# Splitting five and six probability blocks into near-equal groups in a causal attention kernel

## The chip, the core and the metric

The kernel runs on one core of one Trainium2 chip. The metric is device time in microseconds (us) of one launch. Of the core's engines TensorE (PE, with PEld its weight loads), VectorE (DVE), ScalarE (ACT) and GpSimd (POOL) compute; SyncE (SP) starts most of the DMAs.

## The reference, cut to what matters

The input x is 2 x 1024 x 256. Two attention layers and two mixture-of-experts layers follow one another, each added to x. Both attention layers have 16 query heads of width 64, one key and value head that all share, a causal mask and one extra "null" key. Layer 0 adds a relative-position bias, layer 1 a given bias:

```
sim  = einsum('bhid,bjd->bhij', q, k) + bias
sim  = where(causal_mask, neg, sim)
attn = softmax(sim)
out  = einsum('bhij,bjd->bhid', attn, v)
x    = x + layernorm(out @ Wo, g_out)
```

The experts (gate, up, down, top two of eight) come after and have nothing to do with the change.

## The kernel before, in words

**Steps.** A step is one attention layer, one tile of 128 query rows, one batch entry and one head. Four heads of one batch entry make a unit, eight units make a tile, eight tiles a layer: 2 x 8 x 8 x 4 = 512 steps. Because of the causal mask, tile t (0 to 7) needs nk = t + 1 blocks of 128 keys. Inside a unit the text calls the steps a, b, c and d (k = 0 to 3 in the code).

**What a step does.** PE computes the scores (L1593, L1594). DVE adds the bias and takes the row maximum (`biased`, L1197). ACT takes the exponential (`probs`, L790). PE then turns the probabilities block by block (128 x 128, through `ident`, recorded at L1715) into a PSUM bank `tp`; ACT copies the bank to half precision (`p_hi`, L889); DVE subtracts that copy from the bank, which gives the remainder (`p_lo`, L1296); PE multiplies both with the values (`op`, L1394 to L1396, the function `pv`).

**Groups.** A bank holds four blocks, so a step's blocks are handled in groups of up to four, and the class `Plan` (L54) lists them: `(step, first block, blocks)`. One group means one batch of transposes, one `p_hi`, one `p_lo` and one batch of value products. Steps of up to four blocks have one group, all others two. There are two banks, taken in turn (`tp[gi % 2]`, gi being the number of the group over the whole kernel), so where each step has two groups the first group of every step lies in the same bank. `p_hi` and `p_lo` have four buffers each.

**Order.** Each engine's program is written out by hand, step by step (n is the step). PE (L1556 on): scores of step n + 3; in step a the output projection, in step b the next query projection, in step d the transposes of the queries (L1617); then per group the transposes of step n and the value products of step n - 1, with small jobs after the first group, among them in step c the transposes of the unit's output (L1687). ACT (L767 on): `probs` of n + 1, then in step a `y_s` (L804), in step b `q_n` (L824, and in layer 0 `q_sq`, L822), in step d `q_b` and `q_a` (L811, L815); then `p_hi` for each group of n, in step c `ot_hi` (L869) after the first. DVE (L1146 on): in step b `o_raw` and `r_den` (L1173, L1176); `biased` of n + 2; in step d the lower half of `q_a` (L1229); then `p_lo` for each group of n, in step c `ot_lo` (L1279) after the first; then small jobs of some units (the output norm's statistics L1354, `q_ss` L1322, sums for the null key L1120 and L1123). Before a batch of transposes PE waits until the `p_lo` that last read this bank is done:

```
if gi >= 2:
    pe.wait_ge(s["p_lo"], gi - 1)
for jj in range(nb):
    last = te.transpose(tp[gi % 2][:, jj * P:(jj + 1) * P], ...
```

The functions that the diff touches and what calls them:

Of the kernel before, what the change touches and what calls it, by code (L numbers as in the profile page):

```python
# [53 lines left out]
class Plan:  # L54
# [5 lines left out]
    def __init__(self):  # L60
        self.steps = STEPS * UNITS * HU
        self.groups = []
        self.first_group = []
        for n in range(self.steps):
            self.first_group.append(len(self.groups))
            nk = self.tile(n) + 1
            for j in range(0, nk, 4):
                self.groups.append((n, j, min(4, nk - j)))
        self.first_group.append(len(self.groups))

    def tile(self, n):
# [1685 lines left out]
```

How the kernel before makes its waits and increments, by code:

```python
        def load_job(eng, jn):  # L360
            if jn >= 2:
                eng.wait_ge(job_done, job_end[jn - 2])
            if jn in (3, 6):
                eng.wait_ge(s["wnk"], jn // 3)
            for src, at_, (c, n_) in jobs[jn][0]:
                eng.dma_start(stage[:, jn % 2, at_:at_ + c * n_].rearrange("p (c n) -> p c n", c=c),
                              src).then_inc(s_stage[jn % 2], 16)
# [1 line left out]
        def write_table(eng, r):  # L369
            c0 = (TILES - 2 - 2 * r) * P
            w = 2 * P if r else TAB - c0
            if r == 0:
                eng.wait_ge(setup["pad"], 1)
            eng.wait_ge(setup["tab"], r + 1)
            eng.dma_start(table[:, c0:c0 + w], tab[:, c0:c0 + w]).then_inc(table_in, 16)
# [1 line left out]
        def load_bias(eng, g):  # L377
            step, hg = g // HG, g % HG
            layer, t = step // TILES, step % TILES
            w = P * (t + 1)
            if g >= 2:
                eng.wait_ge(s["biased"], UNITS // HG * HU * (g - 1))
            if layer == 0:
                if g % (2 * HG) == 0:
                    eng.wait_ge(table_in, 16 * (g // (2 * HG) + 1))
                src = bass.AP(table.tensor, hg * HU * TAB + (TILES - 1 - t) * P, [[1, P], [TAB, HU], [1, w]])
            else:
                src = a["fside_16xSxS_0"][hg * HU:(hg + 1) * HU, t * P:(t + 1) * P, 0:w]\
                    .rearrange("h p j -> p h j")
            eng.dma_start(bias[:, g % 2, :, 0:w], src).then_inc(s_bias[g % 2], 16)
```

## Time and profile before

| what | value |
|---|---|
| median of 3 runs | 1670.32 us (1668.46 to 1671.62) |
| the profiled execution | 1670.46 us, span 1668.7 us |
| mean granted TensorE clock | 0.973 of full speed |
| busy over the span | PE 87%, DVE 85%, ACT 73%, POOL 46% |
| `p_lo` (L1296) | 411.9 us in 768 instructions |
| `p_hi` (L889) | 366.6 us in 768 instructions |

The profile shows one execution. A row of the view by lines gives an instruction's line, engine, operation, output and inputs, shape and count, then the busy time in us, the mean of one in ns, and after the second bar the idle time of the engine in front of it with what ended that. The view of stretches gives the busy time of each engine between two times. The timeline lists instructions by start and duration.

### The profile page before, as it was taken

How to read it: one execution, taken by the hardware profiler on the slowest of the kernel's cores; microseconds unless marked ns; L12 is line 12 of the kernel's file. 1: busy time of each engine (PE TensorE's matmuls, PEld its weight loads, DVE VectorE, ACT ScalarE, POOL GpSimd, SP SyncE). 2: the span in 40 equal slices, each digit the busy share in tenths (PEclk: the TensorE clock that was granted, in tenths of full speed). 3: DMA queues.
4: the chain of work that ended last, by engine and by line, in shares of the span. 5: the costliest groups of instructions: out<-in, count | busy, mean ns of one | idle time of the engine just before them, and what ended most of it. 6: DMA issues, size and time to landing. Idle time of an engine off the chain costs nothing.

```text
span 1668.7 us, 44657 instructions
## 1 busy us (share of the span) xinstructions
PE 1449.0 (87%) x15551; PEld 1064.1 (64%) x15551; DVE 1410.1 (85%) x3562; ACT 1215.3 (73%) x3085; POOL 761.5 (46%) x1526
## 2 busy tenths in 40 slices
PE   3667777888999999977778888999999989999998
PEld 2445555666677777765666666777777756666665
DVE  5567777889999999977788888899999979888886
ACT  3667878887889999987888888999999823333332
POOL 5857767453444344456554332323222266632222
PEclk8679999999999999999999999999999999999999
DMA  4001221112212222111222112222214001000000
GB/s 149 21 27 51 62 68 52 59 65 71 77 52 78 90 102 79 59 46 37 63 75 77 59 65 71 77 83 90 83 66 153 2 1 45 1 1 1 14 14 26
DMA packets 50753, 96.45 MB, mean 58 GB/s; under 512 B 3732, under 2 KB 27364, under 8 KB 50532
## 3 DMA queue, kind: packets, MB, share of 16 engines
q1 hardware_dynamic: 47988, 92.65, 16.9%
q8 instruction: 128, 2.10, 0.5%
q10 hardware_dynamic: 2544, 0.94, 0.2%
q14 instruction: 93, 0.76, 0.2%
HBM read 91.41 MB, written 2.17 MB: 56 GB/s over the span
## 4 chain that ended last, share of the span: by engine, by line
PE 49%; DVE 20%; ACT 12%; issue 10%; POOL 3%; DVEq 0%; ACTq 0%; POOLq 0%
PE tp L1715 8%; DVE biased L1197 7%; DVE p_lo L1296 6%; ACT p_hi L889 5%; PE sc L1394 4%; PE sc L1593 4%; PE sc L1396 4%; PE sc L1395 4%; PE sc L1594 3%; ACT q_b L811 3%; PE op L1394 2%; ACT probs L790 2%; PE tp L1394 2%; PE tp L1396 2%; PE tp L1395 2%
## 5 line engine op out<-in xcount | busy, mean ns | idle before, releaser
L1296 DVE TENSOR_TENSOR p_lo<-tp,p_hi 128x512 f16<-128x512 f32 (+3 forms) x768 | 411.9, 554 | 109.7 <-ACT p_hi L889 102.6
L790 ACT ACTIVATE probs<-biased,neg_max 128x256 f32<-128x256 f32 (+7 forms) x512 | 395.7, 773 | 16.4 <-DVE neg_max L1197 15.2
L1715 PE MATMUL tp<-ident,probs 128*128 128x128 f32 x2304 | 391.0, 279 | 16.2 <-DVE p_lo L1296 13.7
L889 ACT ACTIVATE p_hi<-tp 128x512 f16<-128x512 f32 (+3 forms) x768 | 366.6, 491 | 29.4 <-PE tp L1715 19.5
L1394 PE MATMUL op<-v_s,p_hi 128*128 128x64 f16 x2304 | 285.6, 194 | 47.8 <-DVE p_lo L1296 31.7
L1593 PE MATMUL sc<-k_a,q_a 128*128 128x512 f16 (+3 forms) x768 | 255.2, 332 | 81.1 <-DVE neg_max L1197 73.5
L1715 PEld LDWEIGHTS tp<-ident,probs 128*128 128x128 f32 x2304 | 268.9, 142 | 51.9 <-issue 34.4
L1396 PE MATMUL op<-v_s,p_lo 128*128 128x64 f16 x2304 | 284.5, 194 | 0.0
L1395 PE MATMUL op<-v_s,p_hi 128*128 128x64 f16 x2304 | 284.5, 194 | 0.0
L1394 PEld LDWEIGHTS op<-v_s,p_hi 128*128 128x128 f16 x2304 | 216.6, 99 | 77.2 <-DVE p_lo L1296 53.2
L1594 PE MATMUL sc<-k_b,q_b 128*128 128x512 f16 (+3 forms) x768 | 243.2, 330 | 0.0
L1395 PEld LDWEIGHTS op<-v_s,p_hi 128*128 128x128 f16 x2304 | 210.8, 99 | 7.9
L1396 PEld LDWEIGHTS op<-v_s,p_lo 128*128 128x128 f16 x2304 | 211.0, 99 | 0.0
L1197 DVE CUSTOM_DVE_ANT_0 biased<-sc,bias,null_t 128x128 f32<-128x128 f32 (+7 forms) x256 | 205.8, 804 | 1.7 <-issue 0.4
L1197 DVE CUSTOM_DVE_ANT_0 biased<-sc,bias,neg_null 128x128 f32<-128x128 f32 (+7 forms) x256 | 205.6, 803 | 1.3
L610 POOL TENSOR_TENSOR denom<-rows,p_null 128x4 f32<-128x4 f32 x128 | 25.6, 200 | 331.9 <-ACT p_null L898 331.9
L534 POOL TENSOR_TENSOR p_lo<-probs,p_hi 128x512 f16<-128x512 f32 x80 | 92.5, 1156 | 175.6 <-ACT p_hi L765 175.6
L1593 PEld LDWEIGHTS sc<-k_a,q_a 128*128 128x128 f16 x768 | 75.1, 98 | 151.6 <-DVE neg_max L1197 92.4
L765 ACT ACTIVATE p_hi<-probs 128x512 f16<-128x512 f32 x80 | 50.4, 630 | 130.9 <-DVE probs L1085 130.9
L578 POOL TENSOR_TENSOR o_n<-o_raw,r_den 128x256 f32<-128x256 f32 x128 | 78.5, 613 | 129.8 <-DVE o_raw L1173 129.1
L1229 DVE TENSOR_TENSOR q_a<-aux,q_b 64x256 f16<-64x256 f32 x256 | 108.2, 423 | 28.5 <-ACT q_b L811 21.1
L811 ACT ACTIVATE q_b<-aux 64x256 f16<-64x256 f32 x256 | 96.5, 377 | 26.1 <-PE aux L1617 20.1
(311 smaller groups left out, 3568.2 us busy)
## 6 DMA issues: line engine op xcount, KB each, us to landing
bias<-rel_table SPq DMA_DIRECT2D x4, 2048.0 KB, 8.4
bias<-in_fside_16xSxS SPq DMA_DIRECT2D x4, 2048.0 KB, 8.3
bias<-rel_table SPq DMA_DIRECT2D x4, 1792.0 KB, 8.2
bias<-in_fside_16xSxS SPq DMA_DIRECT2D x4, 1792.0 KB, 7.1
bias<-rel_table SPq DMA_DIRECT2D x4, 1536.0 KB, 6.8
bias<-in_fside_16xSxS SPq DMA_DIRECT2D x4, 1536.0 KB, 6.7
bias<-rel_table SPq DMA_DIRECT2D x4, 1280.0 KB, 5.7
bias<-in_fside_16xSxS SPq DMA_DIRECT2D x4, 1280.0 KB, 6.3
```

Source lines behind the costliest of these rows:

```text
L790: ac.activation(probs[:, i % 2, 0:w], biased[:, i % 2, 0:w], ACT.Exp, bias=neg_max[:, u % 2, i % HU:i % HU + 1], scale=-1.0, accum_out=row ...
L811: ac.activation(heads(q_b[0:DH, u % 2, :], e), first[e * DH:(e + 1) * DH, 0:UW].rearrange("p (c q) -> p c q", q=P), ACT.Copy)\
L889: ac.activation(p_hi[:, gi % 4, 0:nb * P], tp[gi % 2][:, 0:nb * P], ACT.Copy)\
L1197: ve.tensor_tensor_reduce(out=biased[:, i % 2, 0:w], in0=sc[i % 2][:, 0:w], in1=bias[:, g % 2, i % HU, 0:w], scale=-1.0, scalar=null_of(u) ...
L1229: ve.tensor_tensor(heads(q_a[DH:P, u % 2, :], e), first[e * DH:(e + 1) * DH, 0:UW].rearrange("p (c q) -> p c q", q=P), heads(q_b[0:DH, u % ...
L1296: ve.tensor_tensor(p_lo[:, gi % 4, 0:nb * P], tp[gi % 2][:, 0:nb * P], p_hi[:, gi % 4, 0:nb * P], ALU.subtract).then_inc(s["p_lo"], 1)
L1394: te.matmul(out_, l_hi, r_hi, start=first, stop=False)
L1395: te.matmul(out_, l_hi, r_lo, start=False, stop=False)
L1396: return te.matmul(out_, l_lo, r_hi, start=False, stop=last)
L1593: te.matmul(o_, q_a[:, u % 2, cols], k_a[layer][:, bt, c0:c0 + cw], start=True, stop=False)
L1594: last = te.matmul(o_, q_b[:, u % 2, cols], k_b[layer][:, bt, c0:c0 + cw], start=False, stop=True)
L1715: last = te.transpose(tp[gi % 2][:, jj * P:(jj + 1) * P], probs[:, n % 2, (j0 + jj) * P:(j0 + jj + 1) * P], ident[:, :])
```

## The change

The split of a step's blocks into groups. With nk up to four there is one group as before. Above that the first group has (nk + 1) // 2 blocks and the second the rest.

```
@@ class Plan
             nk = self.tile(n) + 1
-            for j in range(0, nk, 4):
-                self.groups.append((n, j, min(4, nk - j)))
+            first = nk if nk <= 4 else (nk + 1) // 2
+            self.groups.append((n, 0, first))
+            if first < nk:
+                self.groups.append((n, first, nk - first))
```

Everything else in the kernel reads the list.

## Rows read from the trace of the kernel before

**Rows 1.** Busy time by stretch: tiles 4 and 5 of each layer, tile 6 of layer 1

```profile
core 0: us, PE busy (x) PEld busy (x) DVE busy (x) ACT busy (x) POOL busy (x), PEclk, DMA share, GB/s
...
340.80:431.10 90.30, 75.90 (x914) 57.98 (x910) 81.25 (x212) 73.82 (x200) 41.47 (x91) 0.98 0.18 61
431.10:522.40 91.30, 83.16 (x1049) 64.35 (x1048) 83.25 (x197) 81.84 (x202) 41.10 (x91) 1.00 0.21 75
...
967.70:1050.00 82.30, 72.46 (x912) 56.16 (x912) 71.17 (x184) 71.14 (x188) 24.42 (x52) 1.00 0.19 68
1050.00:1136.90 86.90, 81.68 (x1045) 63.84 (x1046) 79.63 (x186) 79.52 (x190) 24.43 (x52) 1.00 0.22 78
1136.90:1228.90 92.00, 89.47 (x1173) 70.66 (x1173) 87.62 (x186) 85.58 (x190) 24.46 (x52) 1.00 0.24 85
```

**Rows 2.** The view by lines, shapes apart, in the tile 4 and 5 stretches, layer 0 first

```profile
L1296 DVE TENSOR_TENSOR p_lo<-tp,p_hi 128x512 f16<-128x512 f32 x32 | 22.1, 689 | 5.2 <-ACT p_hi L889 5.1
...
L1296 DVE TENSOR_TENSOR p_lo<-tp,p_hi 128x512 f16<-128x512 f32 x32 | 22.1, 689 | 5.4 <-ACT p_hi L889 5.1
...
L1296 DVE TENSOR_TENSOR p_lo<-tp,p_hi 128x512 f16<-128x512 f32 x33 | 22.8, 691 | 8.8 <-ACT p_hi L889 7.9
...
L1296 DVE TENSOR_TENSOR p_lo<-tp,p_hi 128x512 f16<-128x512 f32 x32 | 22.1, 690 | 5.7 <-ACT p_hi L889 5.3
```

**Rows 3.** The view by lines of the whole span, shapes apart: both evacuations by width

```profile
L1296 DVE TENSOR_TENSOR p_lo<-tp,p_hi 128x512 f16<-128x512 f32 x384 | 261.6, 689 | 55.4 <-ACT p_hi L889 50.9
L889 ACT ACTIVATE p_hi<-tp 128x512 f16<-128x512 f32 x384 | 227.6, 598 | 25.2 <-PE tp L1715 18.6
L1296 DVE TENSOR_TENSOR p_lo<-tp,p_hi 128x384 f16<-128x384 f32 x128 | 70.7, 552 | 18.6 <-ACT p_hi L889 17.9
L889 ACT ACTIVATE p_hi<-tp 128x384 f16<-128x384 f32 x128 | 62.8, 490 | 2.8 <-PE tp L1715 0.8
L1296 DVE TENSOR_TENSOR p_lo<-tp,p_hi 128x256 f16<-128x256 f32 x128 | 53.6, 418 | 16.6 <-ACT p_hi L889 16.0
L889 ACT ACTIVATE p_hi<-tp 128x256 f16<-128x256 f32 x128 | 49.1, 383 | 0.7
L1296 DVE TENSOR_TENSOR p_lo<-tp,p_hi 128x128 f16<-128x128 f32 x128 | 36.5, 285 | 19.1 <-ACT p_hi L889 17.7
L889 ACT ACTIVATE p_hi<-tp 128x128 f16<-128x128 f32 x128 | 35.5, 277 | 0.7 <-PE tp L1715 0.2
```

**Rows 4.** Timeline of DVE, one unit in tile 4 of layer 1

```profile
982.21 0.89 DVE L1296 TENSOR_TENSOR p_lo<-tp,p_hi 128x512 f16<-128x512 f32 x2 [0.40 <-ACT p_hi L889]
...
984.34 0.89 DVE L1296 TENSOR_TENSOR p_lo<-tp,p_hi 128x512 f16<-128x512 f32 x2 [0.44 <-ACT p_hi L889]
...
985.56 0.85 DVE L1197 CUSTOM_DVE_ANT_0 biased<-sc,bias,null_t 128x640 f32<-128x640 f32 x1
...
986.56 0.89 DVE L1296 TENSOR_TENSOR p_lo<-tp,p_hi 128x512 f16<-128x512 f32 x2
...
988.87 0.69 DVE L1296 TENSOR_TENSOR p_lo<-tp,p_hi 128x512 f16<-128x512 f32 x1
...
992.51 0.89 DVE L1296 TENSOR_TENSOR p_lo<-tp,p_hi 128x512 f16<-128x512 f32 x2 [0.40 <-ACT p_hi L889]
```

**Rows 5.** Timeline of PE in the same unit, and the page's row of the transposes

```profile
983.05 0.63 PE L1715 MATMUL tp<-ident,probs 128*128 128x128 f32 x4 [0.35 <-DVE p_lo L1296]
...
985.29 0.60 PE L1715 MATMUL tp<-ident,probs 128*128 128x128 f32 x4
...
L1715 PE MATMUL tp<-ident,probs 128*128 128x128 f32 x2304 | 391.0, 279 | 16.2 <-DVE p_lo L1296 13.7
```

**Rows 6.** Timeline of ACT in the same unit

```profile
981.58 0.77 ACT L889 ACTIVATE p_hi<-tp 128x512 f16<-128x512 f32 x2
...
983.14 0.38 ACT L804 ACTIVATE y_s<-aux 128x256 f32<-128x256 f32 x1
983.71 0.77 ACT L889 ACTIVATE p_hi<-tp 128x512 f16<-128x512 f32 x2 [0.19 <-PE tp L1715]
...
985.93 0.77 ACT L889 ACTIVATE p_hi<-tp 128x512 f16<-128x512 f32 x2
```

## The prediction

> **Which steps change.** Only steps of five and six blocks do. With seven, (7 + 1) // 2 = 4 and the rest 3, with eight 4 and 4: the old groups. Five and six are tiles 4 and 5, so of 512 steps 2 layers x 2 tiles x 32 = 128 change, and everything else keeps its program. The number of groups stays two a step, so banks, buffers and semaphore counts stay too.
>
> **What bounds the kernel there.** I read the view of stretches first, one stretch for each of the four tiles [rows 1]. No engine is full. In tile 4 of layer 1 DVE works 71.17 of 82.30 us (86%), ACT 71.14 and PE 72.46; in tile 5 of layer 1 DVE has 79.63 of 86.90 (92%), in layer 0 81.25 of 90.30 and 83.25 of 91.30 (90 and 91%). Tile 6 next to them comes to 87.62 of 92.00 (95%), so a step with two groups can be packed tighter than it is in tile 4. The granted clock is 0.98 to 1.00 of full speed in all of them, so nothing is to be had from it. Second, the view by lines tells where DVE's idle time is: in front of the first, 512 wide `p_lo` of a step, waiting for `p_hi`: 5.1, 5.1, 7.9 and 5.3 us in the four stretches, 23.4 together [rows 2]. Third, the timeline of one unit shows why [rows 4 to 6]. The first `p_lo` of step d starts at 982.21 and the one of step a at 984.34, 2.13 apart, and this is a closed loop through one bank: `p_lo` 0.69; 0.15 until PE may overwrite the bank (982.21 + 0.69 = 982.90, transposes at 983.05); 0.66 from the first transpose to `p_hi` at 983.71; `p_hi` 0.60; 0.03 to `p_lo`. The sum is 2.13. Each piece of it depends on the width of the **first** group alone. The second group lies in the other bank and runs in its shadow.
>
> **The change part by part.**
>
> *Work.* The durations are straight lines in the width [rows 3]. `p_lo`: 4 + 1 blocks take 689 + 285 = 974 ns, 3 + 2 take 552 + 418 = 970; 4 + 2 take 1107, 3 + 3 take 1104. `p_hi`: 598 + 277 = 875 against 490 + 383 = 873, and 981 against 980. Transposes and value products are the same in number. So the engines' work changes by under 4 ns a step, 0.5 us at most over 128 steps: taken as nothing. No DMA, SP or POOL instruction is added or moved; loads of the bias wait for `biased` as before and can only come earlier.
>
> *The first group.* It shrinks from 512 to 384 columns. `p_hi` becomes 598 - 490 = 0.11 us shorter, `p_lo` 689 - 552 = 0.14, and the transposes by one block. Four take 0.60 where one takes 0.28 [rows 5], so one more costs (0.60 - 0.28) / 3 = 0.11. The bank loop goes from 2.13 to 2.13 - 0.36 = 1.77.
>
> *The second group.* It grows by the same amounts. In the loop of its own bank 3 blocks need the 1.77 above at most, under today's 2.13, so it does not become the longer loop.
>
> *One unit of tile 4 in layer 1, walked through.* It lasts from 982.21 to 992.51, 10.30 us (the stretch gives 82.30 / 8 = 10.29), counted from step d to step d.
> - Step d: `p_hi` and `p_lo` are shorter by 0.11 and 0.14, so PE gets the bank 0.25 earlier, at 982.80.
> - From a to b PE has work without a gap (scores, projection): 983.05 to 985.29. This part keeps its 2.24, and step b's transposes come 0.25 earlier.
> - ACT in step a: `y_s` runs until 983.14 + 0.38 = 983.52, so `p_hi` can't gain the full 0.36; it starts at about 983.50 in place of 983.71. With its own 0.11, `p_lo` of step a comes at 984.02, 0.32 earlier.
> - Step b: the bank loop would give `p_lo` 0.25 + 0.11 + 0.11 = 0.47 earlier. DVE comes from `biased`, which ended at 985.56 + 0.85 = 986.41 and now ends 0.32 earlier, 986.09; add a few hundredths and `p_lo` starts at 986.12 in place of 986.56: 0.44 gained. DVE is late next.
> - Step c: in this unit DVE has the output norm's statistics between and arrives filled, still 0.44. In a unit without them the loop gives up to 0.36 more, 0.79.
> - Step c to d takes 988.87 to 992.51 = 3.64, through `ot_lo`, the query transposes, `q_b` and `q_a`. It holds one first `p_lo` and one first `p_hi`: 0.25 less.
>
> That is 0.69 here, less 0.11 that the start of the count had already moved: 0.58 for a unit with the norm, and 0.93 without, of which I take 0.85, since ACT (`probs`, then `q_b`) comes within a tenth of being late itself. Two units of a tile have the output norm, three carry the next tile's norm and keys and are as full as those: 5 x 0.58 + 3 x 0.85 = 5.4 us for the tile. This is 68% of the 7.9 us that DVE idles there for `p_hi` [rows 2].
>
> *The other three stretches.* They have 5.1, 5.1 and 5.3 us of the same idle time, and DVE is fuller (90 to 92%). I take 60%: 9.3 us. The bounds: none of it, if DVE and ACT fill the gap with other waits, and all of it, 15.5.
>
> **Sum.** 5.4 + 9.3 = 14.7 us less. The profiled execution took 1670.46 us (span 1668.7), 0.14 above the median shown: 1670.46 - 14.7 = 1655.8. The stretches would then have DVE at 92 to 96%, as tile 6 has today.
>
> **The rivals.**
>
> *Saturation.* DVE is so near full in tile 5 and layer 0 that shorter first groups only move its idle time about: a wait for scores, for `q_b` or for `ot_hi` takes the place of the one for `p_hi`. For it speaks that ACT in tile 5 is as busy as DVE (79.52 beside 79.63 [rows 1]); against it, that tile 6 reaches 95% with the same program. Then tile 4 of layer 1 gives its 5.4 and the rest a sixth of 15.5: 8.0 us, 1662.5. Between these two I leave it a chance of 0.18.
> The Trainium skill ("Perfetto Trace Analysis", section Optimizing Scalar/DVE Operations) says that larger operations help where the engine is saturated, and that breaking them up helps where it isn't but makes others wait. By its first half nothing would come from the stretches whose DVE is counted as full, which is this rival; no row here says at which share that begins.
>
> *All of it.* The whole 23.4 us of waiting goes: 1647.1. The loop's 0.36 is as large as the gaps of 0.40 and 0.44 in [rows 4], which speaks for it; the filled unit above speaks against it.
>
> *No change.* The gap closes, but what sets the end of a unit is the chain of 3.64 from step c to d and PE's 2.24 from a to b, which the first group hardly touches, and each step gained is waited away there. Then at most step d's two pieces remain, 0.25 a unit less what ACT takes back, under 3 us: 1668 to 1670. Against it: both lie in series with the loop, as the walk shows.
>
> *Slower: the second group is late.* Its `p_hi` and its transposes grow by 0.11 each, and DVE asks for it 0.14 earlier. Today the pair of `p_hi` ends 0.77 after its start [rows 6], and DVE, which starts 0.63 after it and comes free 0.89 - 0.29 = 0.60 later [rows 3, 4], asks at 1.23: slack 0.46. Of that 0.36 is used up in tile 4; in tile 5, whose second group is already one block wider, 0.35 - 0.36 leaves nothing. If PE puts the second batch later still (it stands behind value products, in step c behind the output's transposes too), DVE waits there in place of the first group. From 14.7 / 128 = 0.115 us a step on this eats the gain; at 0.15 in all 128 steps it costs 19.2 and the kernel takes 1670.46 - 14.7 + 19.2 = 1675. Against it: in most steps DVE comes to the first `p_lo` later than `p_hi` is ready, which gives slack back.
>
> *Not what it says.* If the seven-block steps changed as well this would show in the counts; by the formula they don't, and I give it no chance.
>
> **How the numbers follow.** A measurement of this kernel can tell about 0.2%, 3.3 us, from no change. Forecast (1651.5 to 1660) 0.58; all of it 0.08; saturation 0.18; these three are faster, 0.84. No change 0.10. Slower 0.06. The range from 1648 to 1667 leaves out about half of the second case and the last two, some 2 in 10.
>
> **What would show it.** In the profile after: `p_lo` with 256 instructions of 512 columns in place of 384, and 320 of 384 columns in place of 128; the totals of `p_lo` and `p_hi` (411.9 and 366.6 us) the same within 1 us; tile 4 of layer 1 at about 77 us and tile 5 at about 84, in layer 0 about 87 and 88; tiles 0 to 3, 6 and 7 unchanged; from step d to a 1.8 to 1.95 in place of 2.13; DVE's idle time in front of the first `p_lo` down to some 8 us in the four stretches. I am wrong if the first `p_lo` still starts 2.13 apart, if idle time of like size stands in front of the second, 256 or 384 wide, `p_lo`, or if these gaps close and the four stretches last as long as before.

## The result and the profile after

The kernel with the change took **1662.09 us** (median of four runs, 1659.40 to 1663.63), the kernel before 1670.33 beside it: ratio 0.9943 [0.9931, 0.9954]. A second series of the same kernel (e8, below) gave 0.9941 [0.9928, 0.9953]. So it is faster by 8.2 us (10.2 in the second series), where 14.7 were forecast. The execution shown here took 1661.22 us, span 1659.3.

The diff adds two lines, so all later lines move by two: `p_lo` is L1298, `p_hi` L891, the transposes L1717, the scores L1595 and L1596, `q_sq` and `q_n` L824 and L826, and the function `pv` L1396 to L1398.

The view of stretches, one row for each tile as in [rows 1]; here each stretch begins with the first `biased` of its tile:

```profile
core 0: us, PE busy (x) PEld busy (x) DVE busy (x) ACT busy (x) POOL busy (x), PEclk, DMA share, GB/s
343.53:432.45 88.92, 75.97 (x917) 58.11 (x914) 81.17 (x213) 74.81 (x200) 41.44 (x91) 0.98 0.18 64
432.45:522.18 89.73, 83.92 (x1052) 64.65 (x1051) 83.09 (x197) 81.19 (x203) 41.10 (x91) 1.00 0.21 75
...
966.55:1045.06 78.51, 73.04 (x913) 56.63 (x913) 71.01 (x183) 71.28 (x187) 24.44 (x52) 1.00 0.20 72
1045.06:1129.38 84.32, 81.40 (x1045) 64.60 (x1046) 79.66 (x185) 77.57 (x190) 24.42 (x52) 1.00 0.22 80
1129.38:1221.11 91.73, 89.42 (x1172) 70.61 (x1171) 87.49 (x186) 85.58 (x190) 24.49 (x52) 1.00 0.23 85
```

Cut at the same instruction, the four changed stretches of the kernel before last 90.34, 91.21, 82.27 and 86.88 us, 350.70 together. Now they sum to 341.47: 1.42, 1.48, 3.76 and 2.56 less, **9.2** together. DVE has the same work in them and is at 91, 93, 90 and 94%. A stretch begins with a `biased`, which DVE does two steps ahead, so it holds the last two steps of the tile before and lacks two of its own. Some of tile 5's gain therefore stands in the stretch of tile 6, whose own steps are as before: 0.26 us in each layer (97.24 to 96.98 and 91.98 to 91.72), 9.7 in all. Tiles 3 and 7 have not changed; tiles 0 to 2 vary by up to 2.7 us between profiles of code that is equal there.

`p_lo` by width, whole span (the answer to [rows 3]):

```profile
L1298 DVE TENSOR_TENSOR p_lo<-tp,p_hi 128x384 f16<-128x384 f32 x320 | 174.0, 553 | 34.1 <-ACT p_hi L891 29.7
L1298 DVE TENSOR_TENSOR p_lo<-tp,p_hi 128x512 f16<-128x512 f32 x256 | 173.1, 687 | 31.1 <-ACT p_hi L891 28.4
L1298 DVE TENSOR_TENSOR p_lo<-tp,p_hi 128x256 f16<-128x256 f32 x128 | 53.5, 418 | 16.5 <-ACT p_hi L891 16.0
L1298 DVE TENSOR_TENSOR p_lo<-tp,p_hi 128x128 f16<-128x128 f32 x64 | 18.5, 289 | 19.3 <-ACT p_hi L891 17.8
```

128 instructions of 512 columns have become 384 wide, 64 of 128 columns have become 256 wide and 64 of 256 have become 384; the total is 412.2 us (411.9 before). `p_hi` comes to 367.9 (366.6 before). The work is the same, as forecast. The idle time in the rows of 256 and 128 columns (16.6 and 19.1 in [rows 3]) says little of the second groups, since these rows hold the only groups of tiles 0 and 1 too. Summed over the second groups of the four stretches alone, DVE's idle time in front of them was 0.00 us before and is 0.50 now.

The first `p_lo` of the steps, in the stretches of [rows 2] (tile 4 of layer 0, tile 5, then layer 1; the few 512 wide ones belong to the step in which a stretch begins or ends):

```profile
L1298 DVE TENSOR_TENSOR p_lo<-tp,p_hi 128x384 f16<-128x384 f32 x30 | 16.7, 555 | 3.3 <-ACT p_hi L891 2.7
L1298 DVE TENSOR_TENSOR p_lo<-tp,p_hi 128x512 f16<-128x512 f32 x2 | 1.4, 690 | 0.4 <-ACT p_hi L891 0.4
...
L1298 DVE TENSOR_TENSOR p_lo<-tp,p_hi 128x384 f16<-128x384 f32 x62 | 32.7, 552 | 3.9 <-ACT p_hi L891 3.3
...
L1298 DVE TENSOR_TENSOR p_lo<-tp,p_hi 128x384 f16<-128x384 f32 x30 | 16.7, 556 | 4.0 <-ACT p_hi L891 2.9
L1298 DVE TENSOR_TENSOR p_lo<-tp,p_hi 128x512 f16<-128x512 f32 x3 | 2.1, 690 | 1.2 <-ACT p_hi L891 1.2
...
L1298 DVE TENSOR_TENSOR p_lo<-tp,p_hi 128x384 f16<-128x384 f32 x62 | 33.1, 553 | 2.9 <-ACT p_hi L891 1.7
```

The idle time in front of them was 5.2 + 5.4 + 8.8 + 5.7 = 25.1 us [rows 2] and is 3.7 + 3.9 + 5.2 + 2.9 = 15.7 (tile 5's rows hold both groups). It fell by 9.4, about the whole gain, and not to the 8 us that were forecast. So something still holds DVE there, and the question is what.

The timeline of DVE, two units of tile 4 in layer 1, the first with the output norm as in [rows 4], steps d, a, b, c and d, and last step d of the next:

```profile
980.60 0.89 DVE L1298 TENSOR_TENSOR p_lo<-tp,p_hi 128x384 f16<-128x384 f32 x2 [0.16 <-ACT p_hi L891]
...
982.43 0.89 DVE L1298 TENSOR_TENSOR p_lo<-tp,p_hi 128x384 f16<-128x384 f32 x2
...
984.68 0.89 DVE L1298 TENSOR_TENSOR p_lo<-tp,p_hi 128x384 f16<-128x384 f32 x2 [0.17 <-ACT p_hi L891]
...
987.00 0.55 DVE L1298 TENSOR_TENSOR p_lo<-tp,p_hi 128x384 f16<-128x384 f32 x1
...
990.40 0.89 DVE L1298 TENSOR_TENSOR p_lo<-tp,p_hi 128x384 f16<-128x384 f32 x2 [0.16 <-ACT p_hi L891]
...
999.67 0.89 DVE L1298 TENSOR_TENSOR p_lo<-tp,p_hi 128x384 f16<-128x384 f32 x2 [0.30 <-ACT p_hi L891]
```

From d to a it is 982.43 - 980.60 = 1.83 in place of 2.13, and of DVE's wait of 0.44 in step a 0.14 is left (the timeline marks waits of more than 0.15 alone). From c to d it is 3.40 in place of 3.64. From a to b it is still 2.25, and the wait in step b has not shrunk: 0.13 in the unit of [rows 4], 0.17 here. The unit with the norm takes 9.80 (10.30 before), the one without it 999.67 - 990.40 = 9.27 (10.12 before).

Summed from the timeline over the eight units of all four stretches, DVE's idle time in front of the first `p_lo`, by step (us):

| step | before | after | e9 (projection ahead) |
|---|---|---|---|
| a | 7.07 | 2.44 | 2.20 |
| b | **6.51** | **6.19** | **1.13** |
| c | 1.77 | 0.19 | 0.19 |
| d | 8.93 | 5.11 | 4.85 |

Steps a, c and d gave 10.0 us. Step b gave 0.3. Here are PE, ACT and DVE from step a to step b in tile 4 of layer 0, in the timeline of the changed kernel:

```profile
348.29 0.49 PE L1717 MATMUL tp<-ident,probs 128*128 128x128 f32 x3
...
349.08 0.42 PE L1717 MATMUL tp<-ident,probs 128*128 128x128 f32 x2
349.61 0.38 PE L1595 MATMUL sc<-k_a,q_a 128*128 128x512 f16 x1
...
350.15 0.27 PE L1396 MATMUL aux<-wq,moe_w 128*128 128x256 f16 x1
...
350.81 0.49 PE L1717 MATMUL tp<-ident,probs 128*128 128x128 f32 x3
...
351.01 0.38 ACT L824 ACTIVATE q_sq<-aux 128x256 f32<-128x256 f32 x1 [0.28 <-PE aux L1398]
351.29 0.38 ACT L826 ACTIVATE q_n<-aux 128x256 f32<-128x256 f32 x1
351.55 0.77 ACT L891 ACTIVATE p_hi<-tp 128x384 f16<-128x384 f32 x2
...
349.38 0.08 DVE L1199 DVE_READ_ACCUMULATOR2_ANT neg_max<- 128x1 f32 x1
...
352.08 0.89 DVE L1298 TENSOR_TENSOR p_lo<-tp,p_hi 128x384 f16<-128x384 f32 x2 [0.47 <-ACT p_hi L891]
```

PE starts the scores of step b at 349.61, right after DVE's `neg_max` (349.38 + 0.08), which ends `biased` and releases the bank of the scores. The query projection stands behind the scores; ACT waits 0.28 us for it, makes `q_sq` and `q_n`, and only then `p_hi`. The transposes come at 350.81, 2.52 after those of step a. Up to the start of `p_hi` no part of this depends on how wide the first group is. The kernel before has the same wait in the same place:

```profile
346.87 0.38 PE L1593 MATMUL sc<-k_a,q_a 128*128 128x512 f16 x1 [0.22 <-DVE neg_max L1197]
```

### The profile page after: what moved, and what is told of

Read it like the earlier page. It is cut to its first block, busy times and chain, and to the rows that moved or that the text cites. A ratio compares the mean times of both kernels' runs of the same rounds, so it can differ in the third digit from the quotient of the medians.

```text
span 1659.3 us, 44657 instructions
## 1 busy us (share of the span) xinstructions
PE 1450.8 (87%) x15551; PEld 1065.7 (64%) x15551; DVE 1409.3 (85%) x3562; ACT 1214.2 (73%) x3085; POOL 761.6 (46%) x1526
## 4 chain that ended last, share of the span: by engine, by line
PE 53%; DVE 19%; ACT 10%; issue 9%; POOL 3%; DVEq 0%; ACTq 0%; POOLq 0%
PE tp L1717 8%; DVE biased L1199 7%; DVE p_lo L1298 5%; PE sc L1595 5%; PE sc L1396 4%; PE sc L1398 4%; PE sc L1397 4%; PE sc L1596 4%; ACT p_hi L891 4%; ACT q_b L813 3%; PE aux L1396 2%; PE op L1396 2%; PE tp L1396 2%; PE aux L1398 2%; PE aux L1397 2%
## 5 line engine op out<-in xcount | busy, mean ns | idle before, releaser
L1298 DVE TENSOR_TENSOR p_lo<-tp,p_hi 128x384 f16<-128x384 f32 (+3 forms) x768 | 412.2, 553 | 100.9 <-ACT p_hi L891 92.0
L1717 PE MATMUL tp<-ident,probs 128*128 128x128 f32 x2304 | 390.6, 279 | 7.0 <-DVE p_lo L1298 3.5
L891 ACT ACTIVATE p_hi<-tp 128x384 f16<-128x384 f32 (+3 forms) x768 | 367.9, 492 | 18.8 <-PE tp L1717 8.8
L1396 PE MATMUL op<-v_s,p_hi 128*128 128x64 f16 x2304 | 285.8, 194 | 50.2 <-DVE p_lo L1298 31.5
L1595 PE MATMUL sc<-k_a,q_a 128*128 128x512 f16 (+3 forms) x768 | 254.9, 332 | 80.6 <-DVE neg_max L1199 71.9
L1717 PEld LDWEIGHTS tp<-ident,probs 128*128 128x128 f32 x2304 | 267.0, 142 | 39.2 <-issue 22.2
L1398 PE MATMUL op<-v_s,p_lo 128*128 128x64 f16 x2304 | 284.7, 194 | 0.0
L1396 PEld LDWEIGHTS op<-v_s,p_hi 128*128 128x128 f16 x2304 | 215.8, 98 | 80.3 <-DVE p_lo L1298 53.4
L1596 PE MATMUL sc<-k_b,q_b 128*128 128x512 f16 (+3 forms) x768 | 242.8, 330 | 0.0
L1398 PEld LDWEIGHTS op<-v_s,p_lo 128*128 128x128 f16 x2304 | 211.1, 99 | 0.0
L1595 PEld LDWEIGHTS sc<-k_a,q_a 128*128 128x128 f16 x768 | 75.1, 98 | 153.8 <-DVE neg_max L1199 92.6
L761 ACT ACTIVATE biased<-sc 128x512 f32<-128x512 f32 x80 | 47.7, 596 | 90.0 <-PE sc L1398 90.0
```

Source lines behind the costliest of these rows:

```text
L891: ac.activation(p_hi[:, gi % 4, 0:nb * P], tp[gi % 2][:, 0:nb * P], ACT.Copy)\
L1298: ve.tensor_tensor(p_lo[:, gi % 4, 0:nb * P], tp[gi % 2][:, 0:nb * P], p_hi[:, gi % 4, 0:nb * P], ALU.subtract).then_inc(s["p_lo"], 1)
L1396: te.matmul(out_, l_hi, r_hi, start=first, stop=False)
L1398: return te.matmul(out_, l_lo, r_hi, start=False, stop=last)
L1595: te.matmul(o_, q_a[:, u % 2, cols], k_a[layer][:, bt, c0:c0 + cw], start=True, stop=False)
L1596: last = te.matmul(o_, q_b[:, u % 2, cols], k_b[layer][:, bt, c0:c0 + cw], start=False, stop=True)
```

## The experiments

After the result the theory was this: the loop through one bank is real and the change shortens it, and the missing 5.5 us lie in step b, held by PE's order (scores, then projection) and in layer 0 by the two copies. The rival was that DVE is simply near full, so that what one wait gives another takes. Lengths of the four stretches, cut as above (tile 4 and 5 of layer 0, then of layer 1):

| kernel | L0 t4 | L0 t5 | L1 t4 | L1 t5 | sum |
|---|---|---|---|---|---|
| before | 90.34 | 91.21 | 82.27 | 86.88 | 350.70 |
| the change | 88.92 | 89.73 | 78.51 | 84.32 | 341.47 |
| e1 five only | 89.00 | 90.86 | 78.48 | 86.27 | 344.62 |
| e2 six only | 90.34 | 90.06 | 82.31 | 84.92 | 347.62 |
| e3 five as 2 + 3 | 88.76 | 89.54 | 78.01 | 84.06 | 340.37 |
| e4 wide group last | 91.77 | 90.30 | 81.99 | 85.51 | 349.56 |
| e12 before + projection ahead | 88.95 | 90.26 | 82.05 | 86.80 | 348.06 |
| e9 change + projection ahead | 86.62 | 87.90 | 77.67 | 83.21 | 335.40 |

**e1 and e2: one half of the change each.** e1 keeps six blocks as four and two; e2, with `{6: 3}` in the same place, keeps five as four and one.

```
-            first = nk if nk <= 4 else (nk + 1) // 2
+            first = {5: 3}.get(nk, min(nk, 4))
```

> Only steps of five blocks are split anew (3 + 2); six blocks stay 4 + 2. Theory that each tile gains by its own shorter first group: the tile 4 stretches fall as they did with the whole change, 90.3 to about 88.9 us in layer 0 and 82.3 to about 78.5 us in layer 1, together 5.2 us, the tile 5 stretches stay at 91.2 and 86.9, and the time is about 1665 us, ratio 0.997. Rival, that part of the gain comes from outside the changed stretches or from one tile helping the next: the fall is clearly off 5 us, or a tile 5 stretch moves by over 0.5 us.

> Only steps of six blocks are split anew (3 + 3); five blocks stay 4 + 1. Theory that each tile gains by its own shorter first group: tile 5 falls from 91.2 to about 89.7 us in layer 0 and from 86.9 to about 84.3 in layer 1, together 4.0 us, tile 4 stays at 90.3 and 82.3, time about 1666.3 us, ratio 0.9975. Rival, that the tile 5 gain needs tile 4 packed tighter before it: under 2 us.

Measured: e1 1662.87 us, 0.9954 [0.9942, 0.9967]; e2 1665.44, 0.9974 [0.9965, 0.9983]. Tile 5 of layer 1 in the view of stretches, e1 first, then e2:

```profile
1043.13:1129.40 86.27, 81.53 (x1044) 63.71 (x1045) 79.53 (x185) 79.40 (x190) 24.42 (x52) 1.00 0.22 78
```

```profile
1048.17:1133.09 84.92, 81.53 (x1045) 64.69 (x1046) 79.69 (x185) 77.59 (x190) 24.44 (x52) 1.00 0.22 80
```

The stretches lose 6.08 us in e1 and 3.08 in e2, together 9.16 against 9.23: the halves add, and neither takes from the other. By time they are 6.7 and 4.1 us under the kernel before; times scatter too much to test the sum by them. Tile 4 gains 5.13 us in e1 (5.2 expected) and tile 5 gains 3.11 in e2 (4.0 expected). In e1 the tile 5 stretches gain 0.35 and 0.61 without a change of their own; 0.5 had been put down as the sign of one tile helping the next, but these stretches hold the last two steps of tile 4. Tile 5, where DVE was 92% busy [rows 1], gains by its own groups alone (86.88 to 84.92). So 92% was not yet a share of busy time above which nothing can be had.

**e3: five blocks as two and three.** If the first group's width sets the chain from step c to d, a narrower one shortens it again.

```
+            first = {5: 2, 6: 3}.get(nk, min(nk, 4))
```

> Five blocks as 2 + 3 in place of 3 + 2, six as 3 + 3: same widest group, but the first one is narrower by a block. First-group theory: the chain from step c to d, 3.40 us with 3 blocks first, becomes about 3.15 (p_lo shorter by 0.135, p_hi by 0.11), wherever DVE is not full, so tile 4 of layer 1 goes from 78.5 to about 76.5 us and the time is 1 to 2 us under that of the change (about 1660 to 1661, ratio 0.994). Balance theory, by which the widest group of a step sets its pace: nothing moves against the change (within 0.5 us in tile 4 of layer 1, chain c to d still 3.40).

Measured: 1658.65 us, 0.9930 [0.9917, 0.9942]. Steps c and d of the unit without the norm, tile 4 of layer 1, on DVE's timeline:

```profile
994.39 0.42 DVE L1298 TENSOR_TENSOR p_lo<-tp,p_hi 128x256 f16<-128x256 f32 x1
...
997.56 0.94 DVE L1298 TENSOR_TENSOR p_lo<-tp,p_hi 128x256 f16<-128x256 f32 x2 [0.19 <-ACT p_hi L891]
```

From c to d it is 3.17. With first groups of four, three and two blocks this interval is 3.64, 3.40 and 3.16: **0.24 us a block**, which is one block's share of `p_hi` (0.11) and of `p_lo` (0.13). Over the eight units of this tile c to d gains 0.19 on the mean and b to c loses 0.20, so the tile comes to 78.01 us and not to the 76.5 expected. The four stretches gain 1.1 us over the change, of which some 0.4 may be the clock's (last section). The times of e3 and of the change overlap, so by time alone these two are not told apart.

**e4: the wide group last.** One and four, two and four: the first group as narrow as it can be, the loop through the other bank as long as today's.

```
+            first = {5: 1, 6: 2}.get(nk, min(nk, 4))
```

> The old groups in the other order: five blocks as 1 + 4, six as 2 + 4. Theory of the loop through one bank, in which it doesn't matter which group is the wide one: from step d to a 2.13 us returns, now between the second p_lo of the steps, DVE's idle time stands in front of the second p_lo; the chain c to d, which holds only the first group, falls from 3.64 to about 3.2 (there DVE is full). Together tile 4 of layer 1 at 78 to 81 us and the time 1662 to 1668. First group alone decides (latency, not the bank): faster than the change, under 1660 us. Balance alone decides: as before the change, 1669 to 1671.

Measured: 1669.44 us, 0.9994 [0.9986, 1.0003], no change, and above what was expected. `p_lo` in tile 4 of layer 1 by width:

```profile
L1298 DVE TENSOR_TENSOR p_lo<-tp,p_hi 128x512 f16<-128x512 f32 x33 | 22.7, 688 | 8.2 <-ACT p_hi L891 7.6
L1298 DVE TENSOR_TENSOR p_lo<-tp,p_hi 128x128 f16<-128x128 f32 x30 | 8.6, 286 | 0.3
```

Idle time like the 8.8 us of [rows 2] is there again, in front of the second group, and from step d to a the second `p_lo` start 2.12 to 2.13 us apart in all units but one of each tile. So for the loop through a bank it is the **widest** group's width that counts, wherever it lies. Only part of the idle time is the loop's: of 17.0 us in front of the second `p_lo` in the four stretches 7.6 stand in step a and 7.4 in step b, where from a to b it is 2.48 in most units of tile 4 of layer 1, more than the loop. The gain from c to d (3.15 to 3.3 here in seven of eight units) is spent on both. By time alone this is the reading that balance decides; by it c to d would not have fallen. What e4 shows is also the mechanism of the rival that was slower, at full strength, and in the change itself it hardly appears.

**e5 and e6: the query projection behind the first group.** In step b of tiles 4 to 7 PE does the projection after the first group's transposes and value products, and ACT its copies after the first `p_hi`; e5 with the groups of the change, e6 with the old ones.

```
+                late = plan.tile(n) >= 4 if 0 <= n < N else False
...
-                if k == 1 and 0 <= m + 3 < NU:
+                if not late:
+                    project()
...
+                    if j == 0 and late:
+                        project()
```

> The change, and in step b of the steps with two groups (tiles 4 to 7) PE does the query projection behind the first group's transposes and value products, ACT its copies (q_sq, q_n) behind the first p_hi. Theory that what is left of DVE's waiting stands behind the projection of step b (6.2 us in front of the first p_lo of step b in the four stretches): it falls to under 2.5 us and the time is 3 to 6 us under that of the change, tiles 6 and 7 gaining too. Rival, that the wait only moves to the second group, whose transposes and p_hi now stand behind the projection: idle time of like size in front of the second p_lo of step b, time within 1.5 us of the change.

> The old groups (4 + 1, 4 + 2) with the projection moved as in the run before. Theory that the bank loop of the wide first group (2.13 us) and the projection are two limits, one behind the other: with the old groups the loop still holds step d to a and c to d at 2.13 and 3.64 and the moved projection gains under 3 us in tiles 4 and 5. Rival, that the projection alone was the limit: as fast as the change with it.

Measured: e5 1696.47 us, 1.0157 [1.0143, 1.0171]; e6 1706.47, 1.0217 [1.0203, 1.0231]. The wait in front of the first `p_lo` of step b is gone, as meant, but the cost is far above either expectation. Tile 4 of layer 0 in e5, by lines:

```profile
L1308 DVE TENSOR_TENSOR p_lo<-tp,p_hi 128x256 f16<-128x256 f32 x30 | 12.5, 416 | 4.1 <-ACT p_hi L899 4.1
...
L1253 DVE TENSOR_TENSOR xt<-aux,xt 128x512 f16<-128x512 f32 x1 | 0.7, 690 | 2.4 <-ACT moe_w L851 2.4
...
L1264 DVE SCALAR_TENSOR_TENSOR v_s<-aux,v_s 128x128 f16<-128x128 f32 x1 | 0.3, 292 | 2.4 <-ACT v_s L868 2.4
```

The wait moved to the second `p_lo` (4.1), and the next tile's preparation, which uses the same `aux` bank, waits behind the copies (2.4 and 2.4, where it is 0.9 and 0.9 in the change). So this pair says nothing about where the step b wait comes from, except that moving it back is wrong. One thing it does say: 1706.47 - 1696.47 = 10.0 us by time, 371.13 - 363.27 = 7.9 in the four stretches, so the change is worth about as much or a little less here.

**e7 and e8: seven as three and four, and the change once more.** e7 has `nk // 2` in place of `(nk + 1) // 2`, so five as two and three, seven as three and four; e8 is the change itself.

> Five as 2 + 3, six as 3 + 3, seven as 3 + 4: the first group never the wider one. Theory that the first group's width counts wherever DVE isn't full: the chain c to d in tile 6 falls from 3.64 towards 3.40 in the units that show 3.64 today (three or four of eight), since DVE is at 95% there; tile 6 gains 0 to 1.5 us a layer and the time is 0 to 3 us under five as 2 + 3 alone. Rival, that the four-block second group then waits (as with the wide group last): tile 6 slower by 0.5 to 3 us a layer.

> The change itself, on the chip of the other runs of this call, so that they can be set against it: ratio 0.993 to 0.996, tile 4 and 5 stretches as before within 0.3 us.

Measured: e7 1658.82 us, 0.9932 [0.9920, 0.9945]; e8 1659.84, 0.9941 [0.9928, 0.9953]. Tile 6, with seven blocks, does not gain: 97.22 in layer 0 and 92.12 in layer 1, where the same stretches of e8 last 96.97 and 91.71. So it loses 0.25 and 0.41, a little less than the rival's 0.5 to 3. One of its two banks still holds four blocks, which agrees with e4.

**e9 and e12: the projection ahead of the scores.** This is the test of step b. PE does the projection before the scores, which wait for `neg_max`, in tiles 4 to 7; ACT and DVE keep their order. e9 with the groups of the change, e12 with the old ones.

```
+                ahead = 0 <= n < N and plan.tile(n) >= 4
...
+                if ahead:
+                    project()
                 i = n + 3
                 if 0 <= i < N:
...
-                if k == 1 and 0 <= m + 3 < NU:
+                if not ahead:
+                    project()
```

> The change, and in step b of tiles 4 to 7 PE does the query projection ahead of the scores instead of behind them; nothing else moves. Theory that the rest of DVE's waiting in step b stands behind PE's full run from step a to b and, in layer 0, behind ACT's two copies of the projection (q_sq, q_n), which come after it: in layer 0 p_hi of step b starts up to 0.3 us earlier, the idle time in front of the first p_lo of step b (1.8, 2.4, 2.3, 1.1 us in tiles 4 to 7) falls to under half, and the time is 2 to 4 us under the change; in layer 1, with one copy, step b keeps its idle time within 0.5 us a tile. Rival, that the scores, now 0.65 us later, make biased of step c late: new DVE idle time in front of biased, time the same or slower than the change.

> The old groups (4 + 1, 4 + 2) with the projection ahead of the scores in tiles 4 to 7. The four changed stretches took 350.7 us before, 341.5 with the change, 335.4 with the change and the projection ahead. Theory that step b took part of the change's gain away (the step that I had sized too large): with the projection ahead the change is worth 11 to 14 us in the four stretches, so they take 346 to 349 us here, and step a to b can't come under the bank loop's 2.13; time about 1662 to 1665 us. Rival, that the two are separate terms: the stretches take 344.6 (9.2 more than with both), time about 1661 us. Third reading, that the projection alone was behind the old loop as well: under 342 us.

Measured: e9 1651.70 us, 0.9891 [0.9876, 0.9905]; e12 1664.25, 0.9965 [0.9952, 0.9979]. The same step of e9 in the timeline of PE, ACT and DVE:

```profile
347.17 0.49 PE L1727 MATMUL tp<-ident,probs 128*128 128x128 f32 x3
...
347.96 0.42 PE L1727 MATMUL tp<-ident,probs 128*128 128x128 f32 x2
348.21 0.27 PE L1396 MATMUL aux<-wq,moe_w 128*128 128x256 f16 x1
...
348.87 0.38 PE L1623 MATMUL sc<-k_a,q_a 128*128 128x512 f16 x1
...
349.41 0.50 PE L1727 MATMUL tp<-ident,probs 128*128 128x128 f32 x3
...
349.50 0.37 ACT L824 ACTIVATE q_sq<-aux 128x256 f32<-128x256 f32 x1
...
350.03 0.81 ACT L891 ACTIVATE p_hi<-tp 128x384 f16<-128x384 f32 x2
...
350.56 0.89 DVE L1298 TENSOR_TENSOR p_lo<-tp,p_hi 128x384 f16<-128x384 f32 x2
```

After the second batch PE goes on after 348.21 - 347.96 = 0.25 us, where it took 349.61 - 349.08 = 0.53 in the change; the transposes of the two steps are 2.24 apart in place of 2.52; ACT's wait of 0.28 and DVE's of 0.47 are gone. The idle time of step b falls from 6.19 to 1.13 us (table above), also in layer 1, where it was expected to stay; the time fell by more than expected. Tiles 6 and 7, also reordered, give 3.7 of it. Against the rival, DVE's idle time in front of `biased` in the four stretches is as in the change (0.9 us in both).

The four stretches in e9:

```profile
342.40:429.02 86.62, 74.01 (x917) 56.64 (x914) 80.87 (x212) 74.55 (x200) 41.48 (x91) 1.00 0.19 65
...
429.02:516.92 87.90, 81.90 (x1051) 64.40 (x1050) 83.37 (x196) 80.63 (x203) 41.21 (x91) 1.00 0.22 77
...
959.14:1036.81 77.67, 72.28 (x913) 56.24 (x913) 71.03 (x183) 70.82 (x187) 24.49 (x52) 1.00 0.20 72
...
1036.81:1120.02 83.21, 80.25 (x1045) 63.95 (x1046) 79.37 (x186) 77.19 (x190) 24.50 (x52) 1.00 0.22 81
```

With the old groups the reorder brings the four stretches 2.64 us (350.70 to 348.06), with the new ones 6.07. Read the other way: with the projection ahead the change is worth 348.06 - 335.40 = **12.7 us** in place of 9.2, as the theory put down for e12 had it (11 to 14). About 0.4 of the 6.07 and of the 12.7 is the clock's, by the estimate of the last section. So of the 5.5 us missing from the forecast, step b's order held some 3, and e9 shows it. DVE is at 93, 95, 91 and 95% in e9, beyond the change: the rival of saturation, as stated, falls.

**e10 and e11: the best version.** e10 has the groups of e7 and the projection ahead in tiles 4 to 7, e11 in all tiles; the second line is e11's.

```
+            first = nk if nk <= 4 else nk // 2
...
+                ahead = 0 <= n < N
```

> Five as 2 + 3, six as 3 + 3, seven as 3 + 4, with the projection ahead of the scores in tiles 4 to 7. If both gains are real and stand in different places they add: 3 to 5 us under the change, about 1655 us. Rival, that DVE, then at 94 to 96% in every tile from 4 on, has nothing left to give: within 1 us of the better of the two alone.

> As the run before, with the projection ahead of the scores in step b of all tiles. In tiles 0 to 3 a step has one group and PE is not full; theory that q_n and q_sq are late there too: tiles 0 to 3 of layer 0 gain 1 to 5 us together. Rival, that the scores are what those tiles wait for: tiles 0 to 3 slower by 0 to 5 us.

Measured: e10 1648.69 us, 0.9873 [0.9856, 0.9889]; e11 **1638.46** (1636.95 to 1640.22), 0.9811 [0.9796, 0.9826]. e10 is 3.0 us under e9, of which the four stretches give 0.7 and tile 6 gives 0.9. e11 beats both kernels. Its tiles 0 to 3 gain where e10's do not (tile 3 of layer 0 74.04 against 77.06, tiles 2 and 3 of layer 1 61.44 and 68.14 against 63.37 and 71.03; in the first of these e10 has a fall of the granted clock, 0.98 against 1.00, in the other two neither has). It is a wait in the same step: DVE's idle time in front of step b's `p_lo` falls from 2.98, 3.04 and 3.93 us in these tiles to 0.74, 0.67 and 1.06.

## Why the prediction was right, and where not

The range (1648 to 1667) holds the time. The case with the chance of 0.58 (1651.5 to 1660) is missed by 2 us in the first series and just met in the second (1659.84). So the range holds the time partly by luck: it was drawn to take in the rival of saturation, whose 1662.5 came nearest for another cause. The mechanism was right, and one term of the sum was too large.

- **Which steps change, and the work: right.** The counts by width are those forecast, `p_lo` 0.3 us from its old total. `p_hi` grew by 1.3, where 1 was allowed. The granted clock of the four stretches is as before.
- **The loop through one bank: right.** From d to a 1.83 (forecast 1.8 to 1.95). e4 shows from the other side that a four-block group on one bank keeps 2.12 to 2.13, and tile 6 in e7 agrees (2.14 to 2.25 in seven of eight units). The Trainium skill ("Perfetto Trace Analysis", section Optimization Strategy) says that a gap that repeats for a stretch on the engine that should be full can mean too little PSUM for the next piece of work. The trace agrees as far as it goes, since the 0.40 of step d returns from one unit to the next (982.21 and 992.51 in [rows 4]) and is part of the loop through one bank; no run had a third bank.
- **The chain from c to d: right in size.** "It holds one first `p_lo` and one first `p_hi`: 0.25 less"; measured 3.64 to 3.40.
- **The walk through one unit: half right.** The walked unit lost 0.50 (forecast 0.58), the unit without the norm 0.85 (as taken). But "5 x 0.58 + 3 x 0.85" took these for all eight. From step d to step d the eight units lost 0.46, 0.50, 0.85, 0.61, 0.34, 0.42, 0.32 and 0.82 us. Four of them, not three, carry the next tile's norm and keys (the fourth to the seventh); these and the two with the output norm lost 0.44 on the mean, the third and the eighth 0.85 and 0.82. Together that is 4.3 in place of 5.4, and 3.76 in the stretch as cut.
- **The other three stretches: the term that failed.** "I take 60%: 9.3 us"; they gave 1.42 + 1.48 + 2.56 = 5.5, which is 35%. Layer 0 misses most: 88.9 and 89.7 us, where 87 and 88 were forecast. The step behind it is that all waiting for `p_hi` was put down to the loop. "From a to b PE has work without a gap. This part keeps its 2.24" was read in one unit of layer 1 and carried to all. In layer 0 PE has a gap there, the scores' wait for `neg_max`, and behind it come the projection and ACT's two copies: 2.52 from transposes to transposes. In layer 1 it grew to 2.32 (981.31 to 983.63), since there too the scores now wait for `neg_max` (done at 982.29, scores at 982.44). A quarter of the waiting (6.51 of 24.3 us; 3.89 of 10.6 in layer 0) stood in step b and did not move.
- **The rival of saturation** gave 1662.5, next to what was measured, for a cause that isn't the one. Its list did hold "a wait for scores", and that is what took over; but it put this down to how full DVE is. The Trainium skill ("Perfetto Trace Analysis", section Optimizing Scalar/DVE Operations) says that larger operations can help if the engine is saturated. That decides nothing here: at 92% tile 5 of layer 1 gained 2.6 us with as many operations as before, of more equal size.
- **Slower, by the second group:** 0.5 us more idle time in front of the second `p_lo` in the four stretches, all in step b of tile 5. The slack counted (0.46 in tile 4, nothing to spare in tile 5) was about right. *No change* and *all of it* fall by the time.

Still open: some 2 us between the 12.7 of e9 and e12 and the forecast's 14.7 (12.7 less 0.4 for the clock, and 0.7 more in the stretches of tile 6). In e9 4.85 us of waiting remain in step d, behind the query's copies: in the first unit of tile 4 in layer 1 PE turns the blocks from 970.73 on, but ACT starts `p_hi` at 972.40, right behind `q_a` (971.74 + 0.63). No run took these away.

## What to carry to other kernels

Where groups go through banks in turn, look for a loop through one bank (write, copy, read again, release): here the widest group on a bank set its period, 2.13 us with four blocks and 1.83 with three. So equal groups with the same work can be faster on an engine that looks nearly full. Before such a gain is summed over all steps, sort the waits that are to go by the step in which they stand, and look in each step at what else arrives at the same time: here one step in four was held by the order of PE's work. Where an engine does its work in the order written, as PE did here (scores at 349.61, projection at 350.15), work that waits for nothing is worth trying ahead of work that waits, both with the change and without: it brought the four stretches 6.1 us in the one case (some 0.4 of it the clock's) and 2.6 in the other. Put behind the first group, the same work made the kernel 34 us slower than the change (e5).

## What was not expected of the hardware

A short fall of TensorE's granted clock comes and goes with small edits. In tile 4 of layer 0 it drops for some 3 us in the kernel before, in the change (both series), e1, e2, e5, e6 and e12, but not in e3, e4, e7, e9, e10 and e11. Stretches of 3 us, of the change, then of e9:

```profile
400.00:403.00 3.00, 2.01 (x17) 1.47 (x17) 2.93 (x9) 1.68 (x4) 2.03 (x4) 0.86 0.00 0
403.00:406.00 3.00, 3.00 (x28) 2.29 (x28) 2.66 (x7) 2.90 (x8) 0.58 (x2) 0.57 0.00 0
```

```profile
400.00:403.00 3.00, 2.59 (x31) 1.86 (x30) 2.87 (x8) 2.54 (x8) 0.48 (x2) 1.00 0.00 0
403.00:406.00 3.00, 3.00 (x39) 2.52 (x37) 2.93 (x10) 2.98 (x10) 1.80 (x5) 1.00 0.01 3
```

A granted clock of 0.57 is for the most part the lower level, 1.2 GHz; PE does 28 matmuls in the 3 us where e9 does 39. Before it fell PE was busy for 2.01 of 3 us, in e9 at the same time for 2.59; but in the 3 us before that e9's PE was the less busy one (1.45 against 1.92), so what decides was not found. The unit in which this lies is 0.77 us shorter in e9 than in the change (11.68 to 10.91, from `biased` to `biased`), the two units after it 0.36 and 0.30. So some 0.4 us is the clock's; this is an estimate, from the difference between these units.
